# Batched token roots, high parts between sigmoids, two gate biases on VectorE, and channel pairs side by side

### What is the reference?

```python
def layer(z):                       # z = group norm of x
    zn = layer_norm(z)
    a = sigmoid(zn @ W_ag + b_ag) * (zn @ W_ap + b_ap)
    b = sigmoid(zn @ W_bg + b_bg) * (zn @ W_bp + b_bp)
    g = sigmoid(zn @ W_g + b_g)
    tri = einsum('...ikc,...jkc->...ijc', a, b)
    return g * (layer_norm(tri) @ W_z + b_z)
x = x + layer0(group_norm(x))
x = x + layer1(group_norm(x))
```

### Which lines change?

The roots of the tokens' sums of squares are taken in four batches (steps 0, 1, 2 to 3, 4 to 7), and the sums stand ahead of later steps' products on VectorE. High parts 3 to 7 stand each behind one of the first sigmoids. The gate biases of steps 6 and 7 move from GpSimd to VectorE, behind the last gated product. Each token's projection begins at half a bank, and `ab` holds two channels side by side, so that the gated product goes through both reads and its write in neighbouring pairs and the einsum reads with a stride of two elements. The copy of bank 4 moves from VectorE to ScalarE, and the sums of the channels of banks 6 and 7 are accumulated from `ab` in place of the copied banks.

```diff
@@ -47,11 +47,10 @@
...
 P1 = PG * B
+PJ_STEP = BANK // 2
 D_BUFS = 6
 NORM_DVE = 2
-NORM_LAG = 2
-STD_LAG = 1
-HIGH_LAG, HIGH_FIRST = 3, 5
+STD_BATCHES = ((0, 1), (1, 2), (2, 4), (4, 8))
...
@@ -61,12 +60,13 @@
...
 CE = BANK // N
-COPY_DVE = (2, 4, 6)
+COPY_DVE = (2, 6)
 COPIES_ACT = E_BANKS - len(COPY_DVE)
...
 PLAIN_PE = range(PLAIN_POOL + 1, E_BANKS)
-BIAS_FIRST, BIAS_REST = 7, 3
+BIAS_DVE = 2
+BIAS_POOL = STEPS - BIAS_DVE
...
@@ -155,8 +160,9 @@
...
         sig = sb("sig", [N, N, GATES])
-        ab = sb("ab", [N, VALUES, N])
+        ab = sb("ab", [N, VALUES // 2, N, 2])
         gb = sb("gb", [N, 2, P1, C])
+        gb_dve = sb("gb_dve", [N, P1, C])
...
@@ -318,7 +325,7 @@
...
                 pool.wait_ge(s_sig, GROUPS * L + last_group(k) + 1)
-                n = STEPS * L + k
+                n = BIAS_POOL * L + k
                 if n >= 2:
...
@@ -352,7 +359,7 @@
...
                 pool.wait_ge(s_upd, STEPS * L + k + 1)
-                pool.wait_ge(s_xb, STEPS * L + k + 1)
+                pool.wait_ge(s_xb, BIAS_POOL * L + k + 1)
                 nc.gpsimd.tensor_tensor(xa_step(k), xa_step(k), upd[:, k % UPD_BUFS, :].rearrange("j (b w) -> j b w", b=B),
...
@@ -368,15 +375,12 @@
...
                     low_part(L, k)
-                for k in range(BIAS_FIRST):
+                for k in range(BIAS_POOL):
                     gated_bias(L, k)
...
                     gate_scale(L, k)
-                    if k == BIAS_REST:
-                        for rest in range(BIAS_FIRST, STEPS):
-                            gated_bias(L, rest)
                     if k - RESULT_LAG in RESULT_POOL[L]:
...
@@ -431,32 +435,29 @@
...
                     for part in range(2):
-                        mm = nc.tensor.matmul(ps[:, pj_bank(g) + i, 0:2 * PROJ], zt[:, p // 2, :],
-                                              w_pair[:, L, part].rearrange("r b w -> r (b w)"),
+                        out_pair = ps[:, pj_bank(g) + i, :].rearrange("q (b w) -> q b w", b=2)[:, :, 0:PROJ]
+                        mm = nc.tensor.matmul(out_pair, zt[:, p // 2, :], w_pair[:, L, part],
                                               start=(part == 0), stop=(part == 1))
                 mm.then_inc(s_pj, 1)
+
+            def channel(c):
+                return ab[:, c // 2, :, c % 2]
...
                     c = CE * e + i
-                    mm = nc.tensor.matmul(ps[:, e, N * i:N * (i + 1)], ab[:, C + c, :], ab[:, c, :], start=True, stop=True)
+                    mm = nc.tensor.matmul(ps[:, e, N * i:N * (i + 1)], channel(C + c), channel(c), start=True, stop=True)
                 mm.then_inc(s_tri, 1)
...
+                pe.wait_ge(s_tri_sq, E_BANKS * L + 1)
                 for e in PLAIN_PE:
-                    if e in COPY_DVE:
-                        pe.wait_ge(s_tri_copy_dve, len(COPY_DVE) * L + COPY_DVE.index(e) + 1)
-                    else:
-                        pe.wait_ge(s_tri_copy, act_copies(L, e + 1))
-                    if e == PLAIN_PE[0]:
-                        pe.wait_ge(s_tri_sq, E_BANKS * L + 1)
-                    for i in range(CE):
-                        at = BANK * e + N * i
-                        nc.tensor.matmul(ps[:, PLAIN_BANK, 0:N], ident, tri[:, at:at + N],
-                                         start=(e == PLAIN_PE[0] and i == 0), stop=False)
+                    for c in range(CE * e, CE * (e + 1)):
+                        nc.tensor.matmul(ps[:, PLAIN_BANK, 0:N], channel(C + c), channel(c),
+                                         start=(c == CE * PLAIN_PE[0]), stop=False)
                 pe.wait_ge(s_acc_pool, PLAIN_POOL * (L + 1))
...
@@ -559,9 +560,11 @@
...
-            def token_std(L, k):
-                act.wait_ge(s_ss, STEPS * L + k + 1)
-                nc.scalar.activation(ss[:, 1, step_ps(k)], ss[:, 0, step_ps(k)], ACT.Sqrt, bias=eps[:, :],
+            def token_std(L, batch):
+                first, last = STD_BATCHES[batch]
+                act.wait_ge(s_ss, STEPS * L + last)
+                ps_of = slice(P1 * first, P1 * last)
+                nc.scalar.activation(ss[:, 1, ps_of], ss[:, 0, ps_of], ACT.Sqrt, bias=eps[:, :],
                                      scale=1.0 / C).then_inc(s_std, 1)
...
@@ -571,9 +574,8 @@
...
                 p = group_ps(g)
-                src = ps[:, pj_bank(g):pj_bank(g) + PAIRS, 0:2 * PROJ].rearrange("q n (b w) -> q n b w", b=2)
-                nc.scalar.activation(sig[:, p[0]:p[-1] + 1, :].rearrange("q (n b) w -> q n b w", b=2),
-                                     src[:, :, :, 0:GATES], ACT.Sigmoid).then_inc(s_sig, 1)
+                src = ps[:, pj_bank(g):pj_bank(g) + PAIRS, :].rearrange("q n (b w) -> q (n b) w", w=PJ_STEP)
+                nc.scalar.activation(sig[:, p[0]:p[-1] + 1, :], src[:, :, 0:GATES], ACT.Sigmoid).then_inc(s_sig, 1)
...
@@ -610,21 +612,27 @@
...
                 gn_std(L)
-                for t in range(STEPS + STD_LAG):
-                    if t < STEPS:
-                        square(L, t)
-                    if 0 <= t - STD_LAG < STEPS:
-                        token_std(L, t - STD_LAG)
-                    if 0 <= t - HIGH_LAG < HIGH_FIRST:
-                        high_part(L, t - HIGH_LAG)
+                square(L, 0)
+                token_std(L, 0)
+                square(L, 1)
+                square(L, 2)
+                token_std(L, 1)
+                square(L, 3)
+                high_part(L, 0)
+                square(L, 4)
+                high_part(L, 1)
+                square(L, 5)
+                token_std(L, 2)
+                square(L, 6)
+                square(L, 7)
+                high_part(L, 2)
+                token_std(L, 3)
                 nc.scalar.activation(scratch[:, 2 * L + 1:2 * L + 2], eps[:, :], ACT.Sigmoid)
-                for k in range(min(HIGH_FIRST, STEPS + STD_LAG - HIGH_LAG), HIGH_FIRST):
-                    high_part(L, k)
                 for g in range(GROUPS):
-                    if HIGH_FIRST + g < STEPS:
-                        high_part(L, HIGH_FIRST + g)
                     gates(L, g)
+                    if 3 + g < STEPS:
+                        high_part(L, 3 + g)
...
@@ -634,11 +642,12 @@
...
                 tri_square(L, 3)
+                tri_copy(L, 4)
                 tri_copy(L, 5)
...
                 tri_square(L, 5)
+                tri_square(L, 6)
                 tri_copy(L, 7)
-                tri_square(L, 6)
                 tri_square(L, 7)
...
@@ -689,12 +698,14 @@
...
-            def token_rstd(L, k):
-                dve.wait_ge(s_std, STEPS * L + k + 1)
-                nc.vector.reciprocal(ss[:, 2, step_ps(k)], ss[:, 1, step_ps(k)]).then_inc(s_rstd, 1)
+            def token_rstd(L, batch):
+                first, last = STD_BATCHES[batch]
+                dve.wait_ge(s_std, len(STD_BATCHES) * L + batch + 1)
+                ps_of = slice(P1 * first, P1 * last)
+                nc.vector.reciprocal(ss[:, 2, ps_of], ss[:, 1, ps_of]).then_inc(s_rstd, 1)
             def layer_norm(L, k):
-                dve.wait_ge(s_rstd, STEPS * L + k + 1)
+                dve.wait_ge(s_rstd, len(STD_BATCHES) * L + std_batch(k) + 1)
                 nc.vector.tensor_tensor(zn[:, step_ps(k), :], ps[:, D_BANK + k % D_BUFS, :].rearrange("q (p c) -> q p c", c=C),
...
@@ -702,10 +713,25 @@
...
                 p = group_ps(g)
-                src = ps[:, pj_bank(g):pj_bank(g) + PAIRS, 0:2 * PROJ].rearrange("q n (b w) -> q n b w", b=2)
-                gate = sig[:, p[0]:p[-1] + 1, 0:VALUES].rearrange("q (n b) w -> q n b w", b=2)
-                dst = ab[:, :, g::GROUPS].rearrange("q w (n b) -> q n b w", b=2)
-                nc.vector.tensor_tensor(dst, src[:, :, :, GATES:PROJ], gate, ALU.mult).then_inc(s_ab, 1)
+                src = ps[:, pj_bank(g):pj_bank(g) + PAIRS, :].rearrange("q n (b w) -> q (n b) w", w=PJ_STEP)
+                src = src[:, :, GATES:PROJ].rearrange("q p (v t) -> q v p t", t=2)
+                gate = sig[:, p[0]:p[-1] + 1, 0:VALUES].rearrange("q p (v t) -> q v p t", t=2)
+                nc.vector.tensor_tensor(ab[:, :, g::GROUPS, :], src, gate, ALU.mult).then_inc(s_ab, 1)
+
+            def gated_bias(L, k):
+
+                if k == BIAS_POOL:
+                    dve.wait_ge(s_w, 4 * (L + 1))
+                n = BIAS_DVE * L + k - BIAS_POOL
+                if n >= 1:
+                    dve.wait_ge(s_xb_dve, n)
+                nc.vector.tensor_tensor(gb_dve[:, :, :], sig[:, step_ps(k), 2 * C:GATES],
+                                        b_out[:, L, :].unsqueeze(1).to_broadcast([N, P1, C]), ALU.mult).then_inc(s_gb_dve, 1)
+                dve.wait_ge(s_gb_dve, n + 1)
+                if L == 0:
+                    dve.wait_ge(s_load_xa[k], 16)
+                nc.vector.tensor_tensor(xa_step(k), xa_step(k), gb_dve[:, :, :].rearrange("q (b g) c -> q b (g c)", b=B),
+                                        ALU.add).then_inc(s_xb_dve, 1)
...
@@ -721,7 +747,6 @@
...
                 add_squares(L, 1)
```

(36 more changed lines are left out.)

### What does the profiler show before the change?

One profiled execution on the slowest core, in us unless ns is written; L12 is line 12 of the kernel. 1 busy time (PEld: TensorE's weight loads), 2 busy tenths in 40 slices (PEclk: granted clock), 3 DMA queues, 4 the chain that ended last, 5 costly groups with the idle time before them and its releaser, 6 DMA issues.

```text
span 140.3 us, 2501 instructions
## 1 busy us (share of the span) xinstructions
PE 115.5 (82%) x860; PEld 97.7 (70%) x860; DVE 109.4 (78%) x205; ACT 89.0 (63%) x180; POOL 109.8 (78%) x115
## 2 busy tenths in 40 slices
PE   0499995689996998999768899569999699899910
PEld 0379995347774997899747799236777499889910
DVE  0596499889999189693898599977999738869593
ACT  4020589989899885456452279996898978364300
POOL 4973999699999997299950678879999978559960
PEclk9999999999999999999999999986999999999996
DMA  4999304999100000000000002769000000003434
GB/s 118 354 299 392 119 0 101 93 219 159 36 0 7 0 0 0 5 0 0 0 0 5 0 0 61 177 149 211 7 0 0 2 5 0 0 0 144 160 148 151
DMA packets 20840, 10.95 MB, mean 78 GB/s; under 512 B 17467, under 2 KB 17723, under 8 KB 20828
## 3 DMA queue, kind: packets, MB, share of 16 engines
q1 hardware_dynamic: 20640, 10.69, 30.2%
q10 hardware_dynamic: 188, 0.11, 0.5%
HBM read 4.50 MB, written 2.10 MB: 47 GB/s over the span
## 4 chain that ended last, share of the span: by engine, by line
DVE 32%; POOL 22%; PE 17%; issue 10%; ACT 9%; DMA 4%; SPq 2%; POOLq 0%; DVEq 0%
DVE ab L708 11%; POOL zt L342 9%; PE ps L434 6%; POOL gb L324 6%; DVE ps L759 5%; DVE ss L689 5%; PE ps L420 5%; POOL zn L349 4%; DMA cst<-in_consts 4%; DVE zn L698 4%; SPq L254 2%; DVE bn L664 2%; DVE xa L765 2%; PE ps L500 2%; ACT L621 2%
## 5 line engine op out<-in xcount | busy, mean ns | idle before, releaser
L434 PE MATMUL ps<-w_pair,zt 128*128 128x320 f16 x256 | 38.0, 307 | 6.1 <-DVE zn L698 2.8
L434 PEld LDWEIGHTS ps<-w_pair,zt 128*128 128x128 f16 x256 | 24.8, 100 | 19.0 <-issue 9.4
L708 DVE TENSOR_TENSOR ab<-ps,sig 128x256 f32<-128x256 f32 x64 | 34.9, 609 | 2.8 <-ACT sig L575 2.8
L575 ACT ACTIVATE sig<-ps 128x384 f32<-128x384 f32 x64 | 30.8, 490 | 4.3 <-PE ps L434 1.7
L349 POOL TENSOR_TENSOR zn<-sig,zt 128x512 f32<-128x512 f32 x16 | 16.4, 1050 | 6.8 <-DVE zt L749 6.0
L330 POOL TENSOR_TENSOR xa<-xa,gb 128x512 f32<-128x512 f32 x16 | 20.4, 1276 | 1.3
L313 POOL TENSOR_TENSOR hl<-zn,hl 128x496 f16<-128x496 f32 x16 | 17.8, 1132 | 4.6 <-ACT hl L569 4.4
L324 POOL TENSOR_TENSOR gb<-sig,b_out 128x512 f32<-128x512 f32 x16 | 20.4, 1277 | 0.0
L490 PE MATMUL ps<-w_out,zn 128*128 128x128 f32 x128 | 17.0, 277 | 0.1
L444 PE MATMUL ps<-ab 128*128 128x128 f32 x128 | 14.8, 277 | 2.4 <-DVE ab L708 2.4
L444 PEld LDWEIGHTS ps<-ab 128*128 128x128 f32 x128 | 14.4, 192 | 3.1 <-DVE ab L708 3.1
(11 more groups left out here) (70 smaller groups left out, 166.2 us busy)
## 6 DMA issues: line engine op xcount, KB each, us to landing
xt<-in_xc SPq DMA_DIRECT2D x8, 256.0 KB, 5.0
xa<-in_x SPq DMA_DIRECT2D x8, 256.0 KB, 7.2
out<-xa SPq DMA_DIRECT2D x8, 256.0 KB, 2.0
zt<-hl SPq DMA_TRANSPOSE x16, 2.8
cst<-in_consts SPq DMA_DIRECT2D x1, 128.0 KB, 5.9
raw<-in_weights ACTq DMA_DIRECT2D x1, 100.0 KB
cst<-in_consts SPq DMA_DIRECT2D x1, 64.0 KB, 7.0
cst<-in_consts ACTq DMA_DIRECT2D x1, 3.0 KB, 3.7
```

The source lines that it names most:

```text
L434: mm = nc.tensor.matmul(ps[:, pj_bank(g) + i, 0:2 * PROJ], zt[:, p // 2, :], w_pair[:, L, part].rearrange("r b w -> r (b w)"), start=(part ...
L575: nc.scalar.activation(sig[:, p[0]:p[-1] + 1, :].rearrange("q (n b) w -> q n b w", b=2), src[:, :, :, 0:GATES], ACT.Sigmoid).then_inc(s_si ...
L708: nc.vector.tensor_tensor(dst, src[:, :, :, GATES:PROJ], gate, ALU.mult).then_inc(s_ab, 1)
```

### How fast was the old version?

| what | value |
|---|---|
| time, median of 3 runs | 142.15 us (142.13 to 142.43) |
| the profiled execution's own time | 142.19 us |
| its span | 140.3 us |
| TensorE matmul busy | 115.5 us (82%) |
| VectorE busy | 109.4 us (78%) |
| ScalarE busy | 89.0 us (63%) |
| GpSimd busy | 109.8 us (78%) |
| granted TensorE clock, mean | 0.979 |

### Did it help?

New time over old: 1.0092, so slower.

| | before | after |
|---|---|---|
| time, median of 20 runs each | 142.17 us (141.58 to 144.25) | 143.79 us (142.64 to 145.09) |
| ratio, 95% interval | | 1.0092 (1.0069 to 1.0115) |
| span of the profiled execution (its own time) | 140.3 us (142.19) | 142.2 us (144.12) |
| VectorE busy | 109.4 us | 111.5 us |
| ScalarE busy | 89.0 us | 88.1 us |

A median is over all executions of a kernel, while a ratio leaves out those that took over 1.5% more than its fastest, so the two can differ by some tenths of a percent.

A forecast was written before the change was run, and what follows sets the result against it. Four stretches of each layer were taken to set the time, VectorE pacing the projection's end. Gains of 0.8 + 0.8 + 3.0 = 4.6 us lead from 142.15 to 137.6 us, range 135.8 to 140.4.

The forecast's parts named there:

- the way named for it: Gated product's new order costs more: at 750 ns it paces 64 groups, 9 us more, about 147 us; chance of slower 0.09.
- The two biases fit into VectorE's idle time and cost nothing: After the products VectorE waits 3.04 us for its first copy; four bias operations of about 0.69 us, 2.8 in all, fit.
- The batched roots and later high parts earn 0.2 us in layer 0 and 0.6 in layer 1: Ahead of the projection's end: sigmoid's table load about 1 us earlier, VectorE's last normalizations about unmoved; 0.2 and 0.6 us gained.
- A cheaper product gains 0.4 us a layer: End of projection: channel pairs lower the product's 609 ns, but TensorE then paces, so only 0.4 us a layer.
- GpSimd's five sums of banks set the middle: After the products, GpSimd's five additions of banks still set the middle; the moved biases cost about nothing.
- Without GpSimd's last bias the output steps gain 1.6 us in layer 0 and 1.4 in layer 1: Output steps: next gate scale comes 2.6 us late; without that bias VectorE paces, taking back part; 1.6 and 1.4 us gained.

### Why was the prediction wrong?

The main cause: the new order of roots and high parts made GpSimd 2.2 to 2.4 us late, so that GpSimd and VectorE worked at the same time on operations with both operands in SBUF, and there the two take turns. The trace shows GpSimd waiting 2.19 us for the late high parts in both layers; the roots and the high parts were only put back together, so their shares were not measured apart. VectorE's four bias operations took 6.03 us in layer 0 in place of 2.8, its copy of bank 2 came 2.8 us later, and the middles of the layers, from the einsum to the last bank sum, grew by 2.17 and 1.94 us. With the old order of roots and high parts alone put back the changed kernel took 139.2 us in place of 143.8; with GpSimd's overlapping bias left out it took 139.4 us.

The profiled span grew by 1.9 us, where 4.6 us less were forecast. Of the 6.5 us between them 4.1 are the middles, 1.2 the gain that layer 0's output steps missed, and 1.0 what the stretches up to the einsum gained less than forecast. A lower clock is not the cause: at a mean granted clock of 0.993 to 0.995 the changed kernel took 142.6 to 143.3 us and the kernel before 141.5 to 142.3. A slower kernel was given a chance of 0.09, but the way named for it was a product that costs more, and the product got cheaper.

- **The two biases fit into VectorE's idle time and cost nothing: the step that failed.** The 3.04 us of idle time were there, and 0.69 us for each operation is right when GpSimd stands still: with GpSimd's sixth bias left out all four took 0.68 or 0.69 us. But the forecast took the 0.69 us from a copy that reads PSUM, and never asked what GpSimd does at that time. Beside GpSimd, three of the four took 1.65 to 1.67 us. The Trainium skill, SBUF — State Buffer, section "Who interferes with whom", says that a VectorE instruction with two SBUF inputs contends with a GpSimd instruction that reads SBUF, and calls this an exclusive lock, in which the order of issue decides who is blocked. The trace agrees: VectorE's ends follow GpSimd's by 0.54 and 0.55 us, and GpSimd's follow VectorE's by 1.14 us.
- **The batched roots and later high parts earn 0.2 us in layer 0 and 0.6 in layer 1: wrong in what they do to others.** The forecast followed ScalarE's and VectorE's work and never GpSimd's. The table load did come 0.36 us earlier in layer 0 and 0.14 in layer 1, counted from the first centring matmul, not 1 us; VectorE's last normalization ended 0.8 and 1.0 us later, not "about where it did"; and five low parts in place of three had to wait behind that table load. With the biases all put back on GpSimd, this order took 147.3 us, 3.5% more than before.
- **A cheaper product gains 0.4 us a layer: about right in size, by another way, and without use.** The product fell from 609 to 425 ns, so the fear that its new order costs more (750 ns) is refuted. The pace gained nothing: TensorE's run of 92 matmuls in layer 0 took 12.67 us, 551 ns for a group of four, where VectorE had paced at 546 ns. The forecast's own 562 ns for TensorE left nothing to gain there. What came, came at the end, behind the last projection. With the old order of roots and high parts in both kernels, the einsum of layer 1 started 0.36 us earlier with the cheaper product than without it, but the time was the same (139.2 and 139.0 us), as the middles grew by as much. In the changed kernel, roots, high parts and product together gave 0.16 and 0.42 us up to the einsum, where 1.6 were forecast. The Trainium skill, SBUF — State Buffer, section "Door 1: The DMA port swizzle", says that accesses in a row to one 16-byte line run at full rate and each step to a new line costs time. The trace agrees in direction, with 425 ns in place of 609; reads and write changed together, so it doesn't tell which of them paid.
- **GpSimd's five sums of banks set the middle: right, but when they start hangs on VectorE and on GpSimd's own biases.** They waited 1.23 us in layer 0 and 1.96 in layer 1 for VectorE's copy.
- **Without GpSimd's last bias the output steps gain 1.6 us in layer 0 and 1.4 in layer 1: right where TensorE's clock stays up.** Layer 1's end went from 18.84 to 17.22 us. Layer 0's stretch gained only 0.44 us in the changed kernel, where TensorE, idle for 2.48 us ahead of it, ran at 1.2 GHz from 59.3 to 62.6 us; with the channel sums taken from the copied banks, which kept TensorE at 2.4 GHz there, it gained 1.68 us.

### What carries over to other kernels?

Before work is moved from GpSimd into an idle time of VectorE, see where each operand lies and what GpSimd does in that very time: a VectorE operation with two SBUF operands, issued beside a GpSimd operation, also waits for what is left of that one. When an order upstream is changed, follow its effect to every engine that feeds on it, also the one that nobody waits for: here GpSimd's lead was what kept the two apart. And a change of several parts is to be measured part by part, since one part of this one, the move of the two biases, was worth 2 to 3%, and another, the new order of roots and high parts, took more than that back.

### What did the runs show of the hardware?

- VectorE, with two operands in SBUF, and GpSimd held each other up by taking turns, not by a share of the speed: 0.69 us became 1.65 to 1.67, and GpSimd's 1.28 became 1.61 to 1.74, about 1.69 us for one operation of each. VectorE's operations with one operand in PSUM stayed at 685 ns on average in the same kernel, beside GpSimd's sums.
- A gated product of 128x256 values with scattered single writes took 609 ns, nearly as long as one of 128x512 (0.69 us); in pairs it took 425.
- The einsum's 64 passes took 7.81 us with operands two elements apart and 7.41 with operands side by side.
- TensorE, idle for 2.48 us, came back at full clock at 58.11 us and fell to half at 59.3, while it was busy, until 62.6. In layer 1, idle for 2.21 us at the same place, it kept its clock.
